# An attention layer over 128 graphs: the order of TensorE's six products changed, and the other engines' order with it

## The diff under test

TensorE's order in a slot becomes: scores of n, projection of n-2, transposes of n-1, all three q/k chunks, context of n-1, values of n+1. The projection moves one slot later. ScalarE and VectorE take their pieces in another order: the high and low part of the values come first in the next slot, the exponentials stand together, the copy xt_hi and the subtraction xt_lo stand ahead of those for the context. The load of x_in and GpSimd's x_bf are one slot later, and the epsilon is added with a column of constants.

```diff
...
@@ -222,11 +223,11 @@
                         long_met(sp, s, x_quads_loaded[jx], 64)
                         sp.wait_ge(xt_done, s.at(2))
                     x_quads_load(s.at(5), jx)
-                    if s.after(-1):
-                        long_met(sp, s, x_loaded[jx], 16)
-                        sp.wait_ge(x_bf_done, s.at(2))
-                    sp.dma_start(x_in[:, jx, :], x[s.at(5)]).then_inc(x_loaded[jx], 16)
                 if s.has(4):
+                    if s.after(0):
+                        long_met(sp, s, x_loaded[s.j], 16)
+                        sp.wait_ge(x_bf_done, s.at(1))
+                    sp.dma_start(x_in[:, s.j, :], x[s.at(4)]).then_inc(x_loaded[s.j], 16)
                     if s.after(0):
                         long_met(sp, s, adj_loaded[s.j], 16)
                         sp.wait_ge(edges_done, s.at(1))
@@ -247,15 +248,16 @@
             nc.gpsimd.affine_select(out=ident[:], in_=ident[:], compare_op=ALU.not_equal, fill=1.0, base=0,
                                     pattern=[[-1, 128]], channel_multiplier=1).then_inc(ident_made, 1)
             nc.gpsimd.memset(minus_half[:], -0.5).then_inc(consts_made, 1)
-            pool.wait_ge(consts_made, 1)
+            nc.gpsimd.memset(eps_col[:], EPS).then_inc(consts_made, 1)
+            pool.wait_ge(consts_made, 2)
             pool.wait_ge(out_bias_made, 1)
 
             def slot(s):
-                if s.has(2):
-                    jb = (s.j + 2) % RING
-                    pool.wait_ge(x_loaded[jb], s.turn(2, RING))
-                    if s.after(2):
-                        pool.wait_ge(resid_done, s.at(-1))
+                if s.has(1):
+                    jb = (s.j + 1) % RING
+                    pool.wait_ge(x_loaded[jb], s.turn(1, RING))
+                    if s.after(3):
+                        pool.wait_ge(resid_done, s.at(-2))
                     nc.gpsimd.tensor_tensor(x_bf[:, jb, :], x_in[:, jb, :], out_bias[:], ALU.add).then_inc(x_bf_done, 1)
                 if s.has(1):
                     ja = (s.j + 1) % RING
@@ -267,9 +269,8 @@
                                             ALU.add, ALU.mult).then_inc(edges_done, 1)
                 if s.has(-2):
                     h = s.half(0)
-                    long_met(pool, s, mean_done, 1)
                     pool.wait_ge(mean_done, s.at(-1))
-                    nc.gpsimd.tensor_scalar(var_eps[:, h:h + 1], mean_var[:, h, 1:2], EPS, None,
+                    nc.gpsimd.tensor_tensor(var_eps[:, h:h + 1], mean_var[:, h, 1:2], eps_col[:],
                                             ALU.add).then_inc(eps_added, 1)
                     pool.wait_ge(eps_added, s.at(-1))
                     nc.gpsimd.tensor_tensor(rstd[:, h:h + 1], var_eps[:, h:h + 1], minus_half[:],
@@ -280,7 +281,7 @@
                     r = prob_inv[:, s.half(0), :].unsqueeze(2).to_broadcast([TOK, HEADS, TOK])
                     nc.gpsimd.tensor_tensor(p, p, r, ALU.mult).then_inc(probs_done, 1)
 
-            slots(pool, slot, near=range(-1, 6), turns=((RING, 0, 16), (RING, 1, 16)))
+            slots(pool, slot, near=range(-2, 6), turns=((RING, 0, 16), (RING, 1, 16)))
 
         @block.scalar
         def _(act):
@@ -313,36 +314,30 @@
                                      bias=b_col[w][:, c:c + 1]).then_inc(qk_made[i], 1)
 
             def slot(s):
+                if s.has(0):
+                    act.wait_ge(v_done, s.at(1))
+                    nc.scalar.copy(v_hi[:, s.half(0), :], b_ps[:, 0:HID]).then_inc(v_hi_done, 1)
+                    for p in range(CH):
+                        exps(s, p)
                 if s.has(-1):
                     for part, cols in enumerate((slice(0, 512), slice(512, 768))):
                         act.wait_ge(pt_done[part], s.at(0))
                         nc.scalar.copy(pt_hi[:, cols], pc_ps[:, cols]).then_inc(pt_hi_done[part], 1)
-                if s.has(0):
-                    exps(s, 0)
                 if s.qk():
-                    qk_biased(s, 0)
-                    qk_biased(s, 1)
-                if s.has(0):
-                    exps(s, 1)
+                    for i in range(CH):
+                        qk_biased(s, i)
+                if s.has(4):
+                    act.wait_ge(xt_done, s.at(5))
+                    if s.after(0):
+                        act.wait_ge(v_done, s.at(1))
+                    nc.scalar.copy(xt_hi[:, s.parity(0), :, s.half(0) * TOK:(s.half(0) + 1) * TOK],
+                                   xt_full[:, s.half(0)]).then_inc(xt_hi_done, 1)
                 if s.has(-1):
                     act.wait_ge(ctx_done, s.at(0))
                     for h in range(2):
                         rows = slice(HEAD * h, HEAD * (h + 1))
                         last = nc.scalar.copy(ctx_hi[rows], pc3[rows, :, h * TOK:(h + 1) * TOK])
                     last.then_inc(ctx_hi_done, 1)
-                if s.has(0):
-                    exps(s, 2)
-                if s.qk():
-                    qk_biased(s, 2)
-                if s.has(4):
-                    act.wait_ge(xt_done, s.at(5))
-                    if s.after(0):
-                        act.wait_ge(v_done, s.at(1))
-                    nc.scalar.copy(xt_hi[:, s.parity(0), :, s.half(0) * TOK:(s.half(0) + 1) * TOK],
-                                   xt_full[:, s.half(0)]).then_inc(xt_hi_done, 1)
-                if s.has(1):
-                    act.wait_ge(v_done, s.at(2))
-                    nc.scalar.copy(v_hi[:, s.half(1), :], b_ps[:, 0:HID]).then_inc(v_hi_done, 1)
 
             slots(act, slot, near=range(0, 9))
 
@@ -377,20 +372,42 @@
 
             def slot(s):
                 if s.has(0):
+                    dve.wait_ge(v_hi_done, s.at(1))
+                    nc.vector.tensor_tensor(v_lo[:, s.half(0), :], b_ps[:, 0:HID],
+                                            v_hi[:, s.half(0), :].bitcast(F32), ALU.subtract).then_inc(v_lo_done, 1)
+                    long_met(dve, s, ident_made, 1)
                     dve.wait_ge(edges_done, s.at(1))
+                    if s.after(1):
+                        dve.wait_ge(exp_done, s.at(0))
+                    dve.wait_ge(scores_done, s.at(1))
+                    for p in range(CH):
+                        masked_max(s, p)
                 if s.has(-2):
                     h = s.half(0)
                     dve.wait_ge(proj_done, s.at(-1))
                     dve.wait_ge(x_bf_done, s.at(-1))
                     nc.vector.tensor_tensor(resid[:, h, :], o_ps[:, 0:HID], x_bf[:, (s.j - 2) % RING, :],
                                             ALU.add).then_inc(resid_done, 1)
+                    dve.wait_ge(resid_done, s.at(-1))
+                    nc.vector.bn_stats(stats[:], resid[:, h, :]).then_inc(stats_done, 1)
+                    long_met(dve, s, ident_made, 1)
+                    dve.wait_ge(stats_done, s.at(-1))
+                    nc.vector.bn_aggr(mean_var[:, h, :], stats[:]).then_inc(mean_done, 1)
                 if s.has(0):
-                    long_met(dve, s, ident_made, 1)
-                    if s.after(1):
-                        dve.wait_ge(exp_done, s.at(0))
-                    dve.wait_ge(scores_done, s.at(1))
-                    for p in range(CH):
-                        masked_max(s, p)
+                    dve.wait_ge(exp_done, s.at(1))
+                    nc.vector.reciprocal(prob_inv[:, s.half(0), :], prob_sum[:, s.half(0), :]).then_inc(inv_done, 1)
+                if s.has(-1):
+                    for part, cols in enumerate((slice(0, 512), slice(512, 768))):
+                        dve.wait_ge(pt_hi_done[part], s.at(0))
+                        nc.vector.tensor_tensor(pt_lo[:, cols], pc_ps[:, cols], pt_hi[:, cols].bitcast(F32),
+                                                ALU.subtract).then_inc(pt_lo_done[part], 1)
+                if s.has(-2):
+                    h = s.half(0)
+                    dve.wait_ge(rstd_done, s.at(-1))
+                    if s.after(4):
+                        dve.wait_ge(stored[h], s.turn(-4, 2))
+                    nc.vector.tensor_scalar(normed[:, h, :], resid[:, h, :], mean_var[:, h, 0:1], rstd[:, h:h + 1],
+                                            ALU.subtract, ALU.mult).then_inc(normed_done, 1)
                 if s.has(4):
                     long_met(dve, s, ident_made, 1)
                     dve.wait_ge(x_quads_loaded[s.j], s.turn(4, RING, 64))
@@ -399,25 +416,11 @@
                         dve.wait_ge(xt_lo_done, s.at(3))
                     nc.vector.transpose(xt_full[:, s.half(0)].rearrange("p c (i r) -> p i c r", i=QUADS),
                                         x_quads[:, s.j].rearrange("p i (c k) -> p i c k", c=CH)).then_inc(xt_done, 1)
-                if s.has(-1):
-                    for part, cols in enumerate((slice(0, 512), slice(512, 768))):
-                        dve.wait_ge(pt_hi_done[part], s.at(0))
```

(56 more changed lines are left out.)

## The computation

```python
q, k, v = heads(x @ Wq + bq), heads(x @ Wk + bk), heads(x @ Wv + bv)
scores = jnp.einsum('bhqd,bhkd->bhqk', q, k) / np.sqrt(64)
probs = softmax(scores + jnp.where(adj, 0.0, -9e15)[:, None], axis=-1)
ctx = jnp.einsum('bhqk,bhkd->bhqd', probs, v)        # heads back side by side
y = x + ctx @ Wf + bf
out = (y - mean(y)) / sqrt(var(y) + 1e-5)            # float32, (128, 128, 384)
```

## The kernel as it stood

| what | value |
|---|---|
| median of 3 runs | 1258.85 us (1258.71 to 1261.27) |
| profiled execution | 1259.24 us, span 1257.4 us |
| TensorE matmul busy | 1205.5 us (96%) |
| VectorE busy | 980.7 us (78%) |
| ScalarE busy | 816.2 us (65%) |
| GpSimd busy | 458.4 us (36%) |
| TensorE busy from 600 to 700 us | 98.86 of 100 us, granted clock 1.00 |
| start of scores in two graphs in a row | 620.43 and 629.86 us, 9.43 us apart |
| mean of VectorE's xt_lo, and of its v_lo at 620.64 us (same shape) | 1480 ns, 560 ns |

### Profiler output for the unedited kernel

One profiled execution on the slowest core, in us unless ns is written; L12 is line 12 of the kernel. 1 busy time (PEld: TensorE's weight loads), 2 busy tenths in 40 slices (PEclk: granted clock), 3 DMA queues, 4 the chain that ended last, 5 costly groups with the idle time before them and its releaser, 6 DMA issues.

```text
span 1257.4 us, 30876 instructions
## 1 busy us (share of the span) xinstructions
PE 1205.5 (96%) x9222; PEld 1131.5 (90%) x9222; DVE 980.7 (78%) x3083; ACT 816.2 (65%) x2693; POOL 458.4 (36%) x647
## 2 busy tenths in 40 slices
PE   3999999999999999999999999999999999999995
PEld 2899999999999999999999999999999999999994
DVE  3687887887887887788788788788788788788775
ACT  2666666666666666666666666666666666666663
POOL 1233333333333333333333333333333333333331
PEclk8999999999999999999999999999999999999997
DMA  7122222222222222222222222222222222222200
GB/s 172 29 65 59 68 67 58 68 67 58 67 68 58 66 69 58 66 70 58 65 70 58 64 70 59 64 71 58 62 68 63 60 70 63 58 70 65 60 25 26
DMA packets 132131, 80.44 MB, mean 64 GB/s; under 512 B 97680, under 2 KB 132112, under 8 KB 132112
## 3 DMA queue, kind: packets, MB, share of 16 engines
q1 hardware_dynamic: 132112, 80.21, 23.9%
HBM read 54.99 MB, written 25.17 MB: 64 GB/s over the span
## 4 chain that ended last, share of the span: by engine, by line
PE 95%; DVE 2%; issue 1%; ACT 1%; SPq 1%; DMA 0%; POOLq 0%; ACTq 0%; POOL 0%; DVEq 0%
PE b_ps L450 9%; PE b_ps L451 9%; PE b_ps L452 9%; PE sc_ps L465 9%; PE pc_ps L476 8%; PE pc_ps L450 6%; PE o_ps L450 6%; PE o_ps L452 5%; PE o_ps L451 5%; PE a_ps L450 4%; PE c_ps L452 4%; PE a_ps L452 4%; PE a_ps L451 4%; PE c_ps L450 4%; PE c_ps L451 4%; PE pc_ps L451 4%
## 5 line engine op out<-in xcount | busy, mean ns | idle before, releaser
L319 ACT CAST pt_hi<-pc_ps 128x512 fp32r<-128x512 f32 (+1 forms) x256 | 110.2, 483 | 326.6 <-PE pc_ps L476 326.6
L301 ACT ACTIVATE probs<-neg_scores,neg_max 128x128 f32<-128x128 f32 x768 | 302.0, 398 | 4.3 <-DVE neg_max L372 1.1
L281 POOL TENSOR_TENSOR probs<-probs,prob_inv 128x768 f32<-128x768 f32 x128 | 188.3, 1471 | 286.1 <-DVE prob_inv L430 286.1
L434 DVE TENSOR_TENSOR xt_lo<-xt_full,xt_hi 128x384 fp32r<-128x384 f32 x128 | 189.5, 1480 | 68.6 <-ACT xt_hi L341 68.6
L259 POOL TENSOR_TENSOR x_bf<-x_in,out_bias 128x384 f32<-128x384 f32 x128 | 129.9, 1015 | 216.7 <-DVE resid L385 197.5
L372 DVE CUSTOM_DVE_ANT_0 neg_scores<-sc_ps,edge_bias 128x128 f32<-128x128 f32 x768 | 172.0, 286 | 1.3 <-PE sc_ps L465 1.1
L419 DVE TENSOR_SCALAR normed<-resid,mean_var,rstd 128x384 f32<-128x384 f32 x128 | 61.4, 480 | 138.3 <-POOL rstd L275 138.3
L425 DVE TENSOR_TENSOR ctx_lo<-pc_ps,ctx_hi 64x384 fp32r<-64x384 f32 x256 | 142.1, 555 | 19.5 <-ACT ctx_hi L331 5.8
L301 ACT ACTIVATION_READ_ACCUMULATOR probs<-neg_scores,neg_max 128x1 f32 x768 | 147.3, 192 | 0.0
L331 ACT CAST ctx_hi<-pc_ps 64x384 fp32r<-64x384 f32 x256 | 121.4, 474 | 25.8 <-PE pc_ps L452 19.3
L450 PE MATMUL o_ps<-wf_hi,ctx_hi 128*128 128x384 f32 x384 | 130.9, 341 | 5.0 <-DVE ctx_lo L425 5.0
(11 more groups left out here) (88 smaller groups left out, 3425.6 us busy)
## 6 DMA issues: line engine op xcount, KB each, us to landing
x_quads<-in_x_dram SPq DMA_DIRECT2D x512, 48.0 KB, 1.8
x_in<-in_x_dram SPq DMA_DIRECT2D x128, 192.0 KB, 2.4
out_dram<-normed SPq DMA_DIRECT2D x128, 192.0 KB, 1.9
adj_in<-in_adj_dram SPq DMA_DIRECT2D x128, 16.0 KB, 2.0
stage_q<-in_L_gnn_Wq_dram SPq DMA_DIRECT2D x4, 144.0 KB, 2.8
stage_k<-in_L_gnn_Wk_dram SPq DMA_DIRECT2D x4, 144.0 KB, 3.5
stage_v<-in_L_gnn_Wv_dram SPq DMA_DIRECT2D x4, 144.0 KB, 4.1
stage_f<-in_L_gnn_Wf_dram SPq DMA_DIRECT2D x1, 576.0 KB, 6.1
```

Of the source, the lines that this page charges most:

```text
L281: nc.gpsimd.tensor_tensor(p, p, r, ALU.mult).then_inc(probs_done, 1)
L301: last = nc.scalar.activation(probs[:, s.half(0), cols], neg_scores[:, cols], ACT.Exp, scale=-1.0, bias=neg_max[:, s.half(0), h:h + 1], ac ...
L434: nc.vector.tensor_tensor(xt_lo[:, s.parity(0), :, cols], xt_full[:, s.half(0)], xt_hi[:, s.parity(0), :, cols].bitcast(F32), ALU.subtract ...
```

## Timing with the edit

The kernel now needs 3.2% less time.

The changed kernel takes 1219.5 us (median of 4 runs, 1218.99 to 1219.87) against 1258.78 us in the same session (4 runs, 1258.14 to 1261.27): a ratio of 0.9684, 95% interval 0.9667 to 0.9701. That is 3.2% faster. The forecast was 1239 us with a range of 1225 to 1264: the direction was right and the gain, 39 us, is twice what was foreseen.

A forecast was written before the change was run, and what follows sets the result against it. TensorE, busy 98.8%, bounds the loop. Hole 0.36 us less alternation 0.18 nets 0.18 us per graph, times 128: 23 us, so 1236 us; 2 us for the chain and 1 us for ramps give 1239 us, 8 in 10 between 1225 and 1264.

The forecast's parts named there:

- The hole: TensorE ahead of the context: 0.28 us waiting for pt_lo plus 0.08 us slower first matmul, about 0.36 us per graph saved.
- The price of the added alternation: TensorE, projection between scores and transposes: one more fp32/fp32r pair, 0.09 us going in and 0.09 coming out, about 0.18 per graph.
- The tight chain behind the context: ctx_hi and ctx_lo ahead of the next projection: 0.2 to 0.3 us left, partly eaten by xt_hi and xt_lo; 2 us charged.
- The way to slower: VectorE: xt_lo keeps 1.48 us ahead of ctx_lo, TensorE waits, 0.3 us more per graph, about 1277 us; slower 0.22.
- The ramps: Both ends of the kernel, outside the steady loop: longer ramps, 1 us charged.

## Looking back

### Why the gain was forecast right in its source and half in its size

**The main cause of the measured gain is one hole in TensorE's order that no longer exists.** Before, the products of probabilities and values (the context) waited in each graph for VectorE's remainder of the transposed probabilities, pt_lo: 0.28 us of wait, and 0.08 us because the first matmul after it took 0.36 instead of 0.28 us. With the third chunk of the query and key products (q/k) in between, pt_lo is ready 0.7 us early. A graph took 9.43 us and takes 9.10; over the 127 steps from the first scores to the last that is 42.8 us. Closing the same hole in the old kernel only by moving VectorE's transpose of x behind pt_lo gave 1215.2 us, a ratio of 0.965. The change holds that move too, but it is not what closes the hole there, since pt_lo ends no earlier against the transposes (3.13 us after the first of them, 3.03 before): putting the chunk back behind the context in the changed kernel, with ScalarE and VectorE serving the context ahead of it, gave 1282.5 us, with 9.60 us per graph.

- **The hole, 0.36 us per graph: right.** The forecast read it from three lines of the timeline, and q/k and context together became 0.36 us shorter (3.57 + 1.10 to 3.29 + 1.02).
- **The price of the added alternation, 0.18 us per graph: wrong, and this is the step that failed.** The change puts the projection (products in fp32r) between the scores and the transposes (both fp32). The forecast took the loss on the way into the scores (0.09 us) and the loss on the way out of the transposes (0.09 us) and called their sum the price of another pair of passages between fp32 and fp32r matmuls. The passages are not alike. Into the scores the loss is there in both orders. Into the transposes there is none: they started one plain step of 0.18 us behind the projection, and the six of them took 0.57 us where they had taken 0.63 behind the scores. Only the way out of the scores was new, 0.28 us to the second projection matmul instead of 0.18, 0.10 us lost. Net about 0.03 us. Splitting the transposes round a q/k chunk, which adds one more way into them and one more out of them, moved the kernel from 1219.5 to 1220.5 us, within the intervals. 0.18 us charged where about 0.03 was due, 128 times, is 19 us, nearly the whole distance between the 1239 us forecast and 1219.5; the two smaller terms below nearly cancel.
- **The tight chain behind the context: right that it is tight, wrong to charge 2 us for it.** The forecast saw 0.2 to 0.3 us of slack for the high and low part of the context, ctx_hi and ctx_lo, ahead of the next projection; the trace shows 0.19 us and no wait. The projection's move is what gives this slack: with the third chunk ahead of the context and the projection left in its old place, TensorE waited 0.77 us for ctx_lo in each graph, and the kernel took 1327.7 us.
- **The way to slower, xt_lo (the low part of the transposed input) keeping its 1.48 us ahead of ctx_lo: did not happen.** In the kernel before xt_lo ran from 628.54 to 630.04 while GpSimd's multiplication of the probabilities ran from 628.16 to 629.63; now that multiplication ends before xt_lo starts, and xt_lo takes 0.59 us. With the chunk put back, xt_lo meets no GpSimd work and takes 0.56 us. The lengthening passed to normed, the normalised output, 0.48 us before and 1.15 now (621.30 to 622.45), which starts under GpSimd's multiplication of 620.76 to 622.23. The Trainium skill, "SBUF — State Buffer", section "SBUF: two separate sides", describes a pair of ports shared by VectorE and GpSimd that one instruction holds for its whole length, against VectorE operations in a two-port mode, or with two SBUF inputs where the GpSimd operation reads SBUF. The traces agree for xt_lo, which has two SBUF inputs: 1.50 us under the multiplication, ending 0.41 us after it, against 0.56 where GpSimd does nothing. They do not fit in every size: a GpSimd operation of 0.30 us (edge_bias, 623.41 to 623.71) that began 0.11 us ahead of xt_lo in the changed kernel added only 0.03 us to it. No run took the multiplication away by itself. By how much normed's growth delayed x's transpose was not tried on its own; TensorE's projection shows no wait that it could have caused.
- **The ramps, 1 us: too low.** The stretch behind the last scores grew by 3.1 us, since the last projection comes a slot later, and the start gave back 0.5 us, 2.6 us net. The old kernel with only VectorE's transpose moved has no longer ramp and a slightly shorter graph, 9.08 us; that is why it is 4 us ahead of the changed kernel.

### What to carry to other kernels

When an engine is 96% busy, list the start-to-start intervals of its stages over one period: a hole too short for the idle column to put a name to can be the whole gain, and its cure may be one instruction moved on the engine that it waits for, not a new order of the busy one. A cost seen at one kind of passage is not the cost of all: price each passage in a new order by a row that shows the same pair of neighbours, and if there is none, give it a range from zero up. Before a stage is moved ahead, add up how long its consumer's operands take from its new end.

### What the runs showed of the hardware

Passing from a 128-row product to the 64-row scores costs TensorE 0.09 us over a step: the start of the scores lies 0.26 to 0.27 us behind the last matmul. The passage from the projection to the transposes, fp32 too but 128 rows, costs nothing that shows: 0.18 us, a plain step. The Trainium skill, "TensorEngine Tiling (Array Packing)", section "Key Properties", says that a change of tiling mode drains TensorE. The traces agree as far as they go, with 0.26 us against 0.18 on the way in where the row count changes, and no gap where only the type does. But leaving the transposes, with no change of row count, costs 0.08 us too, and no run here changed the row count by itself.

The first matmul after a wait, after the scores or after the transposes takes 0.08 to 0.10 us longer than its neighbours, and the next one starts that much later. In all these places, and at the start of the scores, the weight load starts 0.03 us or less ahead of its own matmul (625.69 and 625.69 us for the first projection matmul behind the scores); in the stream of products it starts 0.11 to 0.18 us ahead, under the matmul before, and so does the transposes' behind the projection (627.18 for 627.36). The late load goes with every one of the losses; that it causes them is not shown.

Six transposes take 0.57 us behind a product, 0.63 behind the scores, and 0.49 when they are split into four and two, each behind a product. Splitting them thus cost about nothing, 0.02 us per graph at most, since leaving them once more takes 0.08.
